# A mixture-of-experts router moved into the steps of the attention before it

### What does this kernel compute?

```python
    x = x + jnp.tanh(g_xattn[0]) * _L0_xattn_ref(_layernorm(x, axis=-1), ...)
    x = x + jnp.tanh(g_ffn[0]) * _L0_ffn_ref(_layernorm(x, axis=-1), ...)
    x = x + jnp.tanh(g_xattn[1]) * _L1_xattn_ref(_layernorm(x, axis=-1), ctx_1024, Wq, Wkv, W0)
    x = x + jnp.tanh(g_ffn[1]) * _L1_ffn_ref(_layernorm(x, axis=-1), gate_w, w1, w2)

    def _L1_ffn_ref(x, gate_w, w1, w2):
        router_logits = jnp.einsum('bsd,de->bse', x, gate_w)
        top_logits, top_idx = jax.lax.top_k(router_logits, TOP_K)          # TOP_K = 2 of 8
        top_w = jax.nn.softmax(top_logits, axis=-1)
        combine = jnp.sum(jax.nn.one_hot(top_idx, N_EXPERTS, dtype=x.dtype) * top_w[..., None], axis=-2)
        h = jax.nn.silu(jnp.einsum('bsd,edf->ebsf', x, w1))
        y = jnp.einsum('ebsf,efd->ebsd', h, w2)
        return jnp.einsum('ebsd,bse->bsd', y, combine)
```

### Which lines change?

The router's buffers exist from the attention on. In step p of batch b the attention also does a part of the router's work for batch b-1 (statistics, normalization, transposes, logits) and batch b-2 (best two, ranks, slots, scatters). The router's transposes, logits and ranks go through the bank `jp`. The statistics and the normalization that the attention itself needs are gathered into steps 4 and 5, its two row transposes into step 6, and the loops over batches are unrolled. The last batch and what is left of the one before stay in the router phase, where w1 is now loaded whole into the buffer of its low part and split there. In the diff, `r1` is b >= 1 and `r2` is b >= 2.

```diff
-            body(0, 0, True, False)
-            with eng.Fori(0, (B - 2) // 2) as i:
-                body(2 * i + 1, 1, False, False)
-                body(2 * i + 2, 0, False, False)
-            body(B - 1, 1, False, True)
+            for b in range(B):
+                body(b, b % 2)
...
+                def turn_rows(r, w, c, s):
+                    if c == 0:
+                        pe.wait_ge(rt.normed, r + 1)
+                        pe.wait_ge(q_lo, s + 2)
+                    else:
+                        pe.wait_ge(rt.copied, DC * r + 1)
+                    for t in range(NT):
+                        last = pe.transpose(jp[:, t * P:(t + 1) * P], rt.rows[:, w, t, c * P:(c + 1) * P], k.ident[:])
+                    last.then_inc(rt.turned, 1)
+
+                def make_logits(r, s):
+                    pe.wait_ge(rt.copied, DC * r + 2)
+                    pe.wait_ge(q_lo, s + 2)
+                    for t in range(NT):
+                        for c in range(DC):
+                            last = pe.matmul(jp[:, t * NE:(t + 1) * NE], rt.xT[:, c, t * P:(t + 1) * P], rt.gw[:, c, :],
+                                             start=(c == 0), stop=(c == DC - 1))
+                    last.then_inc(rt.logits, 1)
+
+                def ranks(r, s):
+                    pe.wait_ge(rt.step, RS * r + 11)
+                    pe.wait_ge(q_lo, s + 2)
+                    pe.matmul(jp[:, 0:NT * NE], rt.tri[:], rt.both[:, bass.ds(NT * r, NT), :], start=True, stop=False)
...
@@ TensorE, in step p, ahead of project_q @@
-                            elif p == PAIRS - 2 and not last:
-                                pe.wait_ge(xn_lo, DC * (b + 1) + 1)
+                            if p == 0 and r2:
+                                pe.wait_ge(rt.step, RS * (b - 2) + 1)
+                            if p == 2 and r2:
+                                pe.wait_ge(rt.step, RS * (b - 2) + 12)
+                            if p == 5 and r1:
+                                pe.wait_ge(rt.copied, DC * b)
...
@@ TensorE, after weigh_v @@
-                        if p in (5, 6) and not last:
+                        if p == 1 and r2:
+                            ranks(b - 2, s)
+                        if p == 4 and r1:
+                            turn_rows(b - 1, 1 - w, 0, s)
+                        if p == 6 and not last:
                             pe.wait_ge(q_lo, s + 2)
-                            turn_xn(b + 1, p - 5, jp[:])
+                            turn_xn(b + 1, 0, jp[:])
+                        if p == 7 and r1 and not last:
...
+                            make_logits(b - 1, s)
 
                         scores(s, p, 3)
                         turn(n + 1, 1)
+                        if p == 4 and r1:
+                            turn_rows(b - 1, 1 - w, 1, s)
+                        if p == 6 and not last:
+                            pe.wait_ge(xn_lo, DC * (b + 1) + 1)
+                            turn_xn(b + 1, 1, jp[:])
...
@@ ScalarE @@
+                        if p == 4 and r1:
+                            copy_rows_T(b - 1, 0)
...
@@ VectorE, between row_max(n + 2, 2) and invert(n + 1, 1) @@
-                        if not last:
-                            if p == 0:
-                                token_stats(b + 1, (0, 1))
-                            if p == 1:
-                                token_stats(b + 1, (2, 3))
-                            if p == 2:
-                                mean_and_var(b + 1)
-                            if p == 3:
-                                normalize(b + 1, (0, 1))
-                            if p == 4:
-                                normalize(b + 1, (2, 3))
+                        if p == 0 and r2:
+                            row.best_two(b - 2)
+                        if p == 1:
+                            if r2:
+                                row.count(b - 2)
+                            if r1:
+                                row.statistics(b - 1)
+                        if p == 2:
+                            if r1:
+                                row.aggregate(b - 1)
+                            if r2:
+                                row.slots(b - 2)
+                        if p == 3 and r1:
+                            row.normalize(b - 1)
+                        if p == 4 and not last:
+                            token_stats(b + 1, range(NT))
+                            mean_and_var(b + 1)
+                        if p == 5 and not last:
+                            normalize(b + 1, range(NT))
                         invert(n + 1, 1)
                         copy_turned(n, 0, u, s)
                         if not (last and p == PAIRS - 1):
                             q_low(s + 1, 1 - u)
...
+                        if p == 1 and r2:
+                            row.places(b - 2, jp[:, 0:NT * NE])
+                        if p == 7 and r1 and not last:
+                            row.take_logits(b - 1, jp[:, 0:NT * NE])
...
@@ GpSimd, in step p @@
+                        if p == 3 and r1:
+                            send.inverse_deviation(b - 1)
+                            send.renumber(b - 1)
+                        if p == 5 and not last:
+                            inverse_deviation(b + 1)
                         divide(n, 0)
+                        if r2 and p in (3, 4):
+                            send.first(b - 2, (2 * (p - 3), 2 * (p - 3) + 1))
+                        if r2 and p == 5:
+                            send.shift(b - 2)
+                        if r2 and p in (6, 7):
+                            send.second(b - 2, (2 * (p - 6), 2 * (p - 6) + 1))
                         if not (last and p == PAIRS - 1):
                             k_low(s + 1, 1 - u)
                         divide(n + 1, 1)
...
+class Routing:
...
+    def did(self, ins, n):
+        ins.then_inc(self.rt.step, 1)
+        self.dve.wait_ge(self.rt.step, n)
...
+    def best_two(self, r):
+        dve, rt, n = self.dve, self.rt, RS * r
+        dve.wait_ge(rt.step, n + 1)
+        for t in range(NT):
+            last = dve.max(rt.top[:, t, :], rt.lg[:, t, :])
+        self.did(last, n + 2)
+        for t in range(NT):
+            last = dve.max_index(rt.idx[:, t, :], rt.top[:, t, :], rt.lg[:, t, :])
+        self.did(last, n + 3)
...
+class Sending:
...
+    def scatter(self, r, n, t, done):
+        rt, u = self.rt, r % 2
+        self.pool.indirect_dma_start(rt.expert_in, bass.IndirectOffsetOnAxis(ap=rt.in_row[:, u, n, t:t + 1], axis=0),
+                                     rt.rows[:, u, t, :], None).then_inc(done, 16)
...
+    def shift(self, r):
+        self.pool.wait_ge(self.rt.first_out, 16 * NT * (r + 1))
...
@@ router phase, L = B - 1 @@
+                for e in range(NE):
+                    sp.dma_start(w1_raw[:, e, :, :], d["w1"][e].rearrange("(c p) n -> p c n", p=P)).then_inc(ro.w1_in, 16)
...
+                send.first(L - 1, range(NT))
+                send.shift(L - 1)
+                send.second(L - 1, range(NT))
+                send.first(L, range(NT))
+                send.shift(L)
+                send.second(L, range(NT))
...
+                for e in range(NE):
+                    act.wait_ge(ro.w1_in, 16 * NE)
+                    act.activation(ro.w1_hi[:, e, :, :], w1_raw[:, e, :, :], ACT.Copy).then_inc(ro.w1_high, 1)
+                    if e == 1:
+                        copy_rows_T()
...
+                row.take_logits(L, lp[L % 2][:])
+                row.best_two(L)
+                row.count(L)
+                row.places(L, rp[L % 2][:])
+                row.slots(L)
+                weights_lo(range(NE))
```

More of the change, by code:

```diff
@@ L1454, in before, with body @@
                     load_k(0, 1)
-                def body(b, w, first, last):
+                def body(b, w):
+                    first, last, r1, r2 = flags(b)
                     for p in range(PAIRS):
@@ L1602, in xn_high, with copy_rows_T @@
                     act.activation(xh[:, w, c, :], bank, ACT.Copy).then_inc(xn_hi, 1)
+                def copy_rows_T(r, c):
+                    act.wait_ge(rt.turned, DC * r + c + 1)
+                    if c == 0 and not (isinstance(r, int) and r == 0):
+                        act.wait_ge(rt.logits, r)
+                    act.activation(rt.xT[:, c, :], jp[:], ACT.Copy).then_inc(rt.copied, 1)
                 def q_high(s, u):
@@ L1730, in normalize @@
                         last.then_inc(xn_ready, 1)
+                row = Routing(dve, k, rt, x_added)
                 def before():
@@ L1770, in body @@
                             q_low(s + 1, 1 - u)
+                        if p == 6 and not last:
+                            xn_low(b + 1, 0, 1 - w, jp[:])
                         row_max(n + 3, 3)
@@ new lines, with __init__, statistics, aggregate @@
+MADE = 9
+class Routing:
+    def __init__(self, dve, k, rt, x_added):
+        self.dve, self.k, self.rt, self.x_added = dve, k, rt, x_added
```

(188 more changed lines are left out.)

271 lines of the change are left out of this document (136 added, 135 removed).

### What does the profiler show before the change?

The page is one execution under the profiler, slowest core; times in us unless marked ns, Lnnn a source line. Parts: engine busy times, 40 slices in busy tenths (PEclk is TensorE's granted clock), DMA queues, the critical chain, the costliest instruction groups (busy, mean ns, idle before and its releaser), DMA issues. The chain is left out here.

```text
span 1932.3 us, 36652 instructions
## 1 busy us (share of the span) xinstructions
PE 1654.0 (86%) x10234; PEld 1321.8 (68%) x10251; DVE 1253.4 (65%) x2844; ACT 959.6 (50%) x2076; POOL 906.4 (47%) x1039
## 2 busy tenths in 40 slices
PE   5576639999979999999999999999997527999990
PEld 3376627777757787777777777787875525888880
DVE  5556746767557777777878777777775752444435
ACT  2244336666556667666667666666664211222220
POOL 2023254444256566665666656566662671222220
PEclk9787669999989999999999999999998557999995
DMA  6355134444442122222222222222210361222218
GB/s 232 89 123 115 39 106 154 164 148 163 150 141 87 59 72 79 72 89 74 68 65 78 72 79 83 67 71 73 72 50 23 118 226 58 71 65 71 71 60 263
DMA packets 115821, 191.13 MB, mean 99 GB/s; under 512 B 13200, under 2 KB 57360, under 8 KB 113360
## 3 DMA queue, kind: packets, MB, share of 16 engines
q1 hardware_dynamic: 104384, 167.29, 28.1%
q0 software_dynamic: 6480, 17.74, 2.5%
q10 hardware_dynamic: 4800, 4.20, 0.7%
HBM read 130.22 MB, written 58.89 MB: 98 GB/s over the span
## 5 line engine op out<-in xcount | busy, mean ns | idle before, releaser
L1796 POOL TENSOR_SCALAR xnT<-xnT,at_inverse_sums 128x512 f32<-128x512 f32 x512 | 349.1, 696 | 337.8 <-DVE at_inverse_sums L1682 334.4
L1511 PE MATMUL at_turned<-ident,xnT 128*128 128x128 f32 x2048 | 267.6, 274 | 1.3 <-POOL xnT L1796 1.0
L1511 PEld LDWEIGHTS at_turned<-ident,xnT 128*128 128x128 f32 x2048 | 240.6, 141 | 37.5 <-POOL xnT L1796 3.8
L1616 ACT ACTIVATE xnT<-at_scores_b,at_neg_max 128x512 f32<-128x512 f32 x256 | 176.6, 690 | 123.1 <-DVE at_neg_max L1688 120.8
L1688 DVE TENSOR_REDUCE at_neg_max<-at_scores_b 128x1 f32<-128x512 f32 x256 | 175.0, 684 | 39.8 <-PE at_scores_b L1503 33.8
L1616 ACT ACTIVATE xnT<-at_scores_a,at_neg_max 128x512 f32<-128x512 f32 x256 | 175.2, 685 | 0.0
L1688 DVE TENSOR_REDUCE at_neg_max<-at_scores_a 128x1 f32<-128x512 f32 x256 | 174.3, 681 | 0.0
L2235 POOL DMA_INDIRECT expert_result<-ex_y,ex_result_numbers x71 | 68.3, 962 | 220.5 <-DVE ex_result_numbers L2340 167.7
L1810 POOL TENSOR_TENSOR at_k_lo_twice<-at_k_raw,at_k_hi_twice 128x512 fp32r<-128x512 f32 x128 | 161.6, 1284 | 0.2 <-POOL at_k_hi_twice L1804 0.2
L2315 ACT ACTIVATE ex_hidden<-ex_h_psum 128x512 f32<-128x512 f32 x71 | 42.4, 597 | 208.0 <-PE ex_h_psum L2266 208.0
L1502 PE MATMUL at_scores_b<-at_k_hi_twice,at_q_stack 128*128 128x512 f32 x256 | 136.1, 532 | 6.5 <-issue 3.8
(11 more groups left out here) (292 smaller groups left out, 3822.0 us busy)
## 6 DMA issues: line engine op xcount, KB each, us to landing
at_k_raw<-k_rows SPq DMA_DIRECT2D x256, 128.0 KB, 2.7
v_rows<-bn_v_out SPq DMA_DIRECT2D x32, 512.0 KB, 2.8
k_rows<-bn_k_out SPq DMA_DIRECT2D x32, 512.0 KB, 2.9
at_w_q<-wq_halves SPq DMA_DIRECT2D x64, 256.0 KB, 2.9
at_v<-v_rows SPq DMA_DIRECT2D x16, 1024.0 KB, 4.8
ex_rows<-expert_in SPq DMA_DIRECT2D x72, 128.5 KB, 2.1
gate_raw_weights<-M_rows SPq DMA_DIRECT2D x16, 512.0 KB, 6.3
x_res<-in_x SPq DMA_DIRECT2D x8, 512.0 KB, 5.2
```

The lines of the kernel that those rows point to most:

```text
L1511: last = pe.transpose(tp[hd][:, j, :], pr[:, m, hd, j * P:(j + 1) * P], k.ident[:])
L1616: act.activation(pr[:, m, hd, :], bank[:], ACT.Exp, bias=nmax[:, m, hd:hd + 1], accum_out=sums[:, m, hd:hd + 1]).then_inc(exped, 1)
L1796: pool.tensor_scalar(pr[:, m, hd, :], pr[:, m, hd, :], rinv[:, m, hd:hd + 1], 1.0, ALU.mult, ALU.mult).then_inc(normed, 1)
```

### How fast was the old version?

| what | value |
|---|---|
| median of 3 runs | 1930.54 us |
| the profiled execution, and its span | 1934.07 us, 1932.3 us |
| busy over the span: TensorE, VectorE, ScalarE, GpSimd | 86%, 65%, 50%, 47% |
| granted TensorE clock, mean | 0.914 |
| load of w2, 4096 KB, from issue to landing | 20.1 us |
| load of one expert's w1, 512 KB | 3.9 us |

### What was expected?

The prediction took TensorE to set the attention's pace, with the router running batch by batch behind it. Removing 66 us there and adding 19 + 26 - 6 = 39 us to the attention gave -27 us: 1903 us, range 1880 to 1924.

### Did it help?

About level: a run takes 0.38% less time than it did.

The changed kernel takes 1921.84 us (median of 6 runs, 1920.31 to 1929.66) against 1930.49 us before (median of 6): a ratio of 0.9962 with a 95% interval of 0.9948 to 0.9976, so 8.7 us faster. The forecast was 1903 us, 27 us faster. The profiled execution's span is 1919.0 us against 1932.3; that one of before was 3.6 us above its median, so the two spans differ by more than the medians do.

What follows compares the result with a forecast made beforehand.

Steps and rivals of the forecast that it cites:

- The router phase: Between the attention's last residual addition and the first expert matmul: only two batches, block tables and w1 remain, removing about 66 us.
- the start of the experts: At the router phase's end: the table chain ends near 1532 us and the experts start near 1541.
- TensorE's new work in the attention: Eight transposes, half of the sixteen-matmul 3.58 us and the ranks: about 3 us a batch, about 19 us over the batches.
- Loop jumps: In the attention's loop over batches: unrolling removes about 6 us of jumps.
- Waits in the attention: Ranks and row transposes wait for q's low part, with new VectorE work ahead: 3 to 7 us a batch, about 26 in all.
- 1.4 us of slack: In the attention's other steps: about 1.4 us of slack for 1.4 to 2.3 us of new work.
- The sum: Whole kernel: 66 us removed from the tail, attention 39 us longer, net -27 us.
- The direction: Whole kernel: faster by over 0.2% at chance 0.88, within 0.2% at 0.04, slower at 0.08.
- its strongest rival: New VectorE and GpSimd work stalls TensorE over 8 us a batch; attention grows 75 us, kernel 1940 us; chance of slower 0.08.

### Why the prediction had the direction and not the size

The main cause of the outcome: the router phase shrank by 78 us, but TensorE lost about 57 us in the attention to waits, and 19 us to new work, since the moved work stands ahead of operations that TensorE waits for. Measured against the same attention with its loop unrolled, the attention grew by 968.8 - 893.2 = 75.6 us. The kernel before with its loop unrolled and the router left where it was took 1922.7 us, and the whole change 1921.8. The move of the router itself brought almost nothing.

- **The router phase.** Forecast 66 us shorter; it was 78, from 127.6 to 49.7. The parts were the right ones (w1, the last logits behind two copies of it, the splits, the tables), but w1 was costed by the 20.1 us of w2's load, while ScalarE started on it 14.1 us after the first issue (1545.48 to 1559.60), and the start of the experts came 5.8 us after the tables' end (1589.14), not 9.
- **TensorE's new work in the attention.** Forecast 19 us, and so it was: the transposes lengthen a step by 1.05 us in the last batch, where TensorE waits only 0.15 us for them, the logits by 1.83 without their wait, the ranks by about 0.1: 7 x 1.05 + 6 x 1.83 + 6 x 0.1 = 18.9 us.
- **Loop jumps.** Forecast 6 us saved; unrolling alone made the attention 8.4 us shorter, 901.6 to 893.2 us.
- **Waits in the attention.** This is the step that failed: forecast 3 to 7 us a batch and 26 in all. They are 75.6 - 18.9 = about 57 us, counting what a lower clock adds. In the trace TensorE is idle 53 us in this attention and 8 us with the loop unrolled alone, and five falls of the clock cost some 1.6 us each; the last 4 us or so are not accounted for.
- **Where the mechanism was right.** It was named for two places, ranks and row transposes: they use the PSUM bank of q's projection and wait for VectorE's low part of q (the operation that takes the low part of the projected q out of that bank), with statistics and counts now ahead of it. Their waits are 2.25 us (13.5 / 6) and 2.2 us (13.1 / 6). With the statistics behind the low part of q, and the same work otherwise, the kernel took 1901.8 us and the attention was 21.3 us shorter.
- **What was missing.** In the other steps the forecast had 1.4 us of slack. That was there: in a step of the kernel before, GpSimd's division ends at 1408.53 us and the transposes that need it start at 1409.92. What its sum had at nothing is that GpSimd's new work can hold up VectorE's. Step 3 lost 2.07 us in most batches, because scatters pushed GpSimd's subtractions for k onto VectorE's normalization, which took 3.88 us instead of 1.38. With the scatters behind the second division of each step that step was back at 14.13 us and the kernel took 1903.7 us; with the normalization alone moved, behind the low part of q, 1911.9.
- **Step 6 and the clock.** Step 6, which now holds both row transposes for the attention's next batch, lost 1.4 us a batch against the two steps that held one each. Setting them apart again did not return it (1921.3 us), since step 5 then waited 1.4 us for the low part of q, behind the normalization that the change put there. And the clock granted after the wait in step 4, at the row transposes, fell in four batches of six (mean 0.72 over 6 us), 1.6 us each, which the sum had not held.
- **The sum.** With the measured terms it is -78 + 19 + 57 - 8 = -10 us, where -27 was forecast. The rest of the kernel hardly moved: from the first expert matmul to the end it is 325 us before and 324 after. With the statistics behind the low part of q and the scatters behind the second division, both at once, the kernel took 1887.5 us, 0.9779 of before, though no work was taken out: waits had taken back what the move could give.
- **The direction was luck.** The forecast named as its strongest rival stalls of over 8 us a batch and an attention 75 us longer, for 1940 us. The stalls came at that size, 57 us over the seven batches in which the moved work runs, and the attention is 67 us longer than before. That the kernel still got faster is due to two terms that erred the other way, the router phase by 12 us and the loop jumps by 2: with these two as forecast the sum is -66 + 19 + 57 - 6 = 4 us slower.

Such a hold-up between two engines is also what the Trainium skill has: in "SBUF — State Buffer", section "Who interferes with whom", it says that `tensor_scalar` can run in a mode that takes the port pair VectorE shares with GpSimd, and that whoever comes second is blocked for the whole instruction. The traces agree that an instruction is held: one of 0.40 us took up to 2.91 beside GpSimd's subtractions, and none more than 0.41 where these ran ahead of the normalization. Who came first they do not settle: in the sixth batch the row of the held instruction starts 0.24 us ahead of the first subtraction and ends 0.15 us behind the second. Not every operation is held: the statistics of step 4 ran beside the same subtractions in 1.39 us, and in 1.41 in the router phase. That the port is what they met is the skill's statement; the runs show that the overlap of these two operations does it.

### What carries over to other kernels?

When work is spread into the steps of a loop that TensorE bounds, list for each place what TensorE waits for next on that engine and put the new work behind it: here, moving statistics behind one operation of 1.39 us and scatters behind one division was worth 34 us, four times the change's own gain. A shared PSUM bank turned an operation that was off the path (the evacuation of q's projection) into one that TensorE waited for, some 2.2 us each time at the ranks and the row transposes. And run the incidental part of a change alone: unrolling by itself took 1922.7 us, the whole change 1921.8.

### What did the runs show of the hardware?

- At a loop's jump back TensorE stood idle for 1.9 us, and over the 6 us behind it the mean granted clock was 0.72, both times. Together the step it falls in took 3.7 us longer (17.88 against 14.13 us). With the loop unrolled neither showed in the attention.
- One wait of some 2.2 us in a stretch where TensorE was otherwise busy can be followed by a lower clock. Behind the wait in step 4 the mean over 6 us was 0.72 in four of six batches of the change, in one with the scatters moved, in three with the normalization moved and in all six with the row transposes apart. Behind the like wait at the ranks it was so in one, none, two and none of six. Everywhere else behind these waits it was 1.00.
- Where the statistics had been moved and TensorE waited 0.17 us or less in step 4, the clock stayed at 1.00 there in all twelve places of two kernels. But such a wait is not needed for a fall: in one of these kernels it fell once behind the sixteen logit matmuls of a step 7 (mean 0.73), at which TensorE had waited 0.15 us. What tells the places apart is open.
- GpSimd's indirect transfers took longer to issue when they started while VectorE was subtracting two SBUF tensors: in the kernel before 1.19 to 1.76 us for the six that started during a split of w1, and 0.96 for the three that started 0.2 to 0.8 us ahead of one. In the router phase after the change, beside the splits of 1570.56 to 1579.72 us, and behind them:

```profile
1572.92 1.97 POOL L2111 DMA_INDIRECT expert_in<-rt_rows,rt_in_row  x1 [0.30 <-issue]
...
1584.61 0.96 POOL L2111 DMA_INDIRECT expert_in<-rt_rows,rt_in_row  x1 [0.30 <-issue]
```
